# LayerNorm-SSM-MoE kernel: the projections of groups 2 to 7 are made from raw x in the opening, and LayerNorm 1 runs three groups ahead

## Chip, cores and metric

The kernel runs on one core of a Trainium2 chip. The metric is device time in microseconds (us), the median of several runs. One execution was recorded by the hardware profiler. Its five engines run in parallel and meet by semaphores: TensorE (PE), VectorE (DVE), ScalarE (ACT), GpSimd (POOL) and the DMA queue of SyncE (SP).

## What is computed

x has 16 batches of 256 tokens with 128 features. c gives six vectors per batch (shift, scale and gate for each half). The first half is a state-space model, the second a mixture of 64 experts of which 8 are chosen for each token. Cut to what matters:

```python
h = _layernorm(x) * (1 + ca) + sa
# attention half: only B and Delta come from h
B_t = einsum('bld,nd->bln', h, WB) + bB            # 64 states
Delta = softplus(einsum('bld,nd->bln', h, Wd) + bd)
dA = exp(A * Delta); dB = (dA - 1) / (A + EPS) * B_t
conv = cumprod(dA); Ct = [1, conv[:-1]]
s = cumsum(dB / (Ct + EPS)); Y = (Ct * Ct * s) @ Wo.T + bo
x = x + ga * Y
h = _layernorm(x) * (1 + cb) + sb
# ffn half: shared expert + 64 experts, top 8 by affinity + bias
x = x + gb * (silu(h @ Ws_up) @ Ws_down + sum_e cw[e] * silu(h @ W_up[e]) @ W_down[e])
```

## The kernel before

The 4096 tokens are worked in 8 groups of 512 (two batches, four tiles of 128 tokens). The expert products are the bulk of the work. Two experts make one chunk of 128 columns, so a group has 32 routed chunks and chunk 0 for the shared expert. Each chunk is two products of 128x128 by 128x512, and each of these is made of three matmuls of type fp32r, from operands that were split in a high and a low part: `up` (lines 1805, 1806, 1809) and `down` (lines 1821, 1822, 1827). Between them ACT takes the silu (line 627), DVE multiplies by the routing weight (`weigh`, line 1124), ACT rounds to the high part (`hi_part`, line 639) and POOL subtracts to get the low part (`lo_part`, line 511).

One `turn` is one pass over the 33 chunks of a group g. Its step j issues `up` of chunk j + 6 and `down` of chunk j, so the engines behind it have their distances fixed in steps. Into the same turn are put the small pieces of two other groups: of g + 1 the end of the first half, LayerNorm 2, the router and the output; of g + 2 LayerNorm 1, the projections, the step size and the state scan. At which step a piece stands is written by hand in tables, one for each engine (`PE_NEXT`, `PE_AHEAD`, `ACT_AHEAD`, `DVE_NEXT`, `DVE_AHEAD`). Every engine runs its own list in order, so a piece that waits holds up all that stands behind it on its engine. Turns 0 to 6 exist; turn 0 and turn 6 are written out, the middle ones are a loop. Turn 6 has no g + 2.

LayerNorm 1 and the projections of group g + 2 take this road in a turn: DVE `moments1_a`, `moments1_b`, `deviations1_a`, `deviations1_b` (mean, variance, and the reciprocal square root by three Newton steps, small operations that each wait for the one before); ACT `normalise1` (four tiles); PE `norm1` (four transposes, line 1638, step 8); ACT `norm1` (scale and shift to `h1T`); PE `project` (four products with 65 columns, line 1664, step 10), whose result holds B and the argument of the step size; ACT `step_size_and_B`. LayerNorm 2 of group g + 1 has the same chain on DVE (`deviations2_a`, `_b`, `_c`), then ACT `normalise2`, PE `norm2` (line 1638, step 13), ACT `norm2`, PE `affinities` (line 1718, step 14).

Ahead of turn 0 stands the opening. There the weights are loaded (SP), split in high and low parts (ACT `split`, `split_down`; POOL), groups 0 and 1 are taken through the first half, and group 0 through LayerNorm 2 and the router (`first_router`, POOL `masks`). PE has little to do there and issues idle transposes of the identity (`keep_busy`, `pulse`, line 1746). `spread_bo` copies the bias row of each batch to all partitions by matmuls, from which ACT fills `bo_rows`.

## Time and profile before

| | us |
|---|---|
| median of 3 runs | 451.07 |
| lowest and highest run | 450.31, 451.08 |
| profiled execution, its time | 449.65 |
| profiled execution, its span | 447.8 |

| engine | busy us | share of the span | instructions |
|---|---|---|---|
| PE | 438.2 | 98% | 2132 |
| DVE | 378.1 | 84% | 1145 |
| ACT | 371.9 | 83% | 746 |
| POOL | 376.7 | 84% | 308 |

The span is the time from the first to the last instruction of the recorded execution; its own time is 1.85 us longer. Busy is the time in which an engine had an instruction under way. A matmul's record is longer than its share of the array's time, since matmuls overlap; what one costs is the distance between the starts of its neighbours. A line such as `L1638 ... x4` is a run of four instructions shown as one. An fp32 matmul is shown as two records, an fp32 transpose and an fp32r matmul as one.

### The profile page before, as it was taken

How to read it: one execution, taken by the hardware profiler on the slowest of the kernel's cores; microseconds unless marked ns; L12 is line 12 of the kernel's file. 1: busy time of each engine (PE TensorE's matmuls, PEld its weight loads, DVE VectorE, ACT ScalarE, POOL GpSimd, SP SyncE). 2: the span in 40 equal slices, each digit the busy share in tenths (PEclk: the TensorE clock that was granted, in tenths of full speed). 3: DMA queues.
4: the chain of work that ended last, by engine and by line, in shares of the span. 5: the costliest groups of instructions: out<-in, count | busy, mean ns of one | idle time of the engine just before them, and what ended most of it. 6: DMA issues, size and time to landing. Idle time of an engine off the chain costs nothing.

```text
span 447.8 us, 9464 instructions
## 1 busy us (share of the span) xinstructions
PE 438.2 (98%) x2132; PEld 351.5 (78%) x2132; DVE 378.1 (84%) x1145; ACT 371.9 (83%) x746; POOL 376.7 (84%) x308
## 2 busy tenths in 40 slices
PE   8898999999999999999999999999999999999997
PEld 6686778877887788877887888877887878888885
DVE  6998887999889988999889988999889976845444
ACT  2758799777997889777987989788987979888884
POOL 2789897988799797988889797988889798879994
PEclk8899999999999999999999999999999999999999
DMA  7890395486754976468653966469762996389840
GB/s 178 181 268 3 91 246 145 108 199 179 209 146 112 229 195 191 105 177 209 188 164 90 247 191 175 128 161 226 182 169 82 241 246 171 102 190 235 229 128 23
DMA packets 45257, 75.45 MB, mean 168 GB/s; under 512 B 14496, under 2 KB 29104, under 8 KB 45232
## 3 DMA queue, kind: packets, MB, share of 16 engines
q1 hardware_dynamic: 42288, 74.37, 64.6%
q10 hardware_dynamic: 2944, 0.80, 0.8%
q8 instruction: 9, 0.15, 0.1%
q14 instruction: 16, 0.13, 0.1%
HBM read 72.00 MB, written 3.15 MB: 168 GB/s over the span
## 4 chain that ended last, share of the span: by engine, by line
PE 87%; SPq 5%; ACT 2%; DVE 2%; DMA 2%; issue 1%; POOL 1%; DVEq 0%; POOLq 0%; ACTq 0%
PE down_ps L1821 13%; PE down_ps L1827 13%; PE down_ps L1822 13%; PE up_ps L1805 12%; PE up_ps L1809 12%; PE up_ps L1806 12%; PE T_ps L1638 2%; DMA stage<-in_L_ffn_W_down 2%; PE Q_ps L1718 2%; SPq L305 1%; PE T_ps L1664 1%; PE Q_ps L1704 1%; SPq L326 1%; SPq L341 1%; PE T_ps L1789 1%
## 5 line engine op out<-in xcount | busy, mean ns | idle before, releaser
L511 POOL TENSOR_TENSOR g_lo<-g_ring,g_hi 128x512 fp32r<-128x512 f32 x254 | 327.2, 1316 | 42.1 <-ACT g_hi L639 40.0
L1124 DVE TENSOR_TENSOR g_ring<-up_ps,cw_b 128x512 f32<-128x512 f32 x248 | 163.1, 683 | 41.5 <-ACT up_ps L627 23.6
L639 ACT CAST g_hi<-g_ring 128x512 fp32r<-128x512 f32 x256 | 157.1, 614 | 21.4 <-PE down_ps L1827 12.0
L627 ACT ACTIVATE up_ps<-up_ps 128x512 f32<-128x512 f32 x248 | 145.1, 585 | 1.7
L1821 PE MATMUL down_ps<-g_hi,down_lo 128*128 128x512 f32 x256 | 105.9, 414 | 0.0
L1827 PE MATMUL down_ps<-g_lo,down_hi 128*128 128x512 f32 x256 | 101.2, 395 | 0.0
L1822 PE MATMUL down_ps<-g_hi,down_hi 128*128 128x512 f32 x256 | 101.1, 395 | 0.0
L1805 PE MATMUL up_ps<-h_hi,up_lo 128*128 128x512 f32 x249 | 98.9, 397 | 0.0
L1809 PE MATMUL up_ps<-h_lo,up_hi 128*128 128x512 f32 x249 | 98.2, 395 | 0.0
L1806 PE MATMUL up_ps<-h_hi,up_hi 128*128 128x512 f32 x249 | 98.1, 394 | 0.0
L1827 PEld LDWEIGHTS down_ps<-g_lo,down_hi 128*128 128x128 f32 x256 | 48.2, 188 | 11.6 <-POOL g_lo L511 0.3
L1805 PEld LDWEIGHTS up_ps<-h_hi,up_lo 128*128 128x128 f32 x249 | 46.9, 188 | 12.5 <-DVE g_ring L1124 1.6
L1821 PEld LDWEIGHTS down_ps<-g_hi,down_lo 128*128 128x128 f32 x256 | 48.3, 189 | 9.6
L1809 PEld LDWEIGHTS up_ps<-h_lo,up_hi 128*128 128x128 f32 x249 | 46.8, 188 | 11.0
L1822 PEld LDWEIGHTS down_ps<-g_hi,down_hi 128*128 128x128 f32 x256 | 48.4, 189 | 8.8
L1806 PEld LDWEIGHTS up_ps<-h_hi,up_hi 128*128 128x128 f32 x249 | 46.9, 188 | 10.7
L1746 PE MATMUL up_ps<-ident 128*128 128x128 f32 x105 | 16.3, 310 | 1.5 <-POOL minus_one L404 1.5
L1746 PEld LDWEIGHTS up_ps<-ident 128*128 128x128 f32 x105 | 13.9, 160 | 2.4 <-POOL minus_one L404 1.5
L469 POOL TENSOR_TENSOR down_lo<-stage,down_hi 128x1024 fp32r<-128x1024 f32 x4 | 9.5, 2370 | 4.0 <-DVE xn L853 2.2
L582 ACT ACTIVATE xn<-x_sb,ln 128x128 f32 (+1 forms) x28 | 11.5, 483 | 1.5 <-DVE ln L897 1.5
L625 ACT ACTIVATE T_ps<-T_ps 128x512 f32<-128x512 f32 x8 | 4.7, 582 | 9.6 <-PE T_ps L1796 9.6
L588 ACT ACTIVATE xn<-x_sb,ln 128x128 f32 (+1 forms) x28 | 11.5, 489 | 0.7 <-DVE ln L1037 0.7
(347 smaller groups left out, 537.4 us busy)
## 6 DMA issues: line engine op xcount, KB each, us to landing
cw_b<-cw_d SPq DMA_DIRECT2D x246, 256.0 KB, 4.2
stage<-in_L_ffn_W_down SPq DMA_DIRECT2D x4, 512.0 KB, 6.2
x_sb<-in_L_attn_x SPq DMA_DIRECT2D x7, 256.0 KB, 6.0
out<-out_sb SPq DMA_DIRECT2D x7, 256.0 KB, 4.1
stage<-in_L_ffn_W_up SPq DMA_DIRECT2D x6, 256.0 KB, 4.8
cw_d<-cw_T SPq DMA_DIRECT2D x16, 64.0 KB, 2.1
stage<-in_L_ffn_W_up ACTq DMA_DIRECT2D x2, 256.0 KB, 6.6
cw_b<-cw_d SPq DMA_DIRECT2D x4, 128.0 KB, 3.0
```

The lines of the kernel that those rows point to most:

```text
L511: nc.gpsimd.tensor_tensor(g_lo[:, half_slot(ch)], g_ring[:, place_of(ch)], g_hi[:, half_slot(ch)].bitcast(fp32), ALU.subtract).then_inc(lo ...
L582: nc.scalar.activation(xn1[:, t], x_sb[:, g, t], ACT.Identity, scale=ln1[:, 0, t:t + 1], bias=ln1[:, 1, t:t + 1]).then_inc(xn1_done, 1)
L627: nc.scalar.activation(up_ps[slot(ch)][:], up_ps[slot(ch)][:], ACT.Silu).then_inc(s_done, 1)
L639: nc.scalar.copy(g_hi[:, half_slot(ch)], g_ring[:, place_of(ch)]).then_inc(hi_done, 1)
L1124: nc.vector.tensor_tensor(g_ring[:, place_of(ch)], up_ps[slot(ch)][:], cw_b[:, q % SLOTS, place * GT:(place + 1) * GT], ALU.mult).then_inc ...
L1746: nc.tensor.transpose(bank[:, 0:P], ident[:], ident[:])
L1805: nc.tensor.matmul(u[:], up_lo[:, ch, :], h2_hi[:], start=True, stop=False)
L1806: middle = nc.tensor.matmul(u[:], up_hi[:, ch, :], h2_hi[:], start=False, stop=False)
L1809: nc.tensor.matmul(u[:], up_hi[:, ch, :], h2_lo[:], start=False, stop=True).then_inc(up_done, 1)
L1821: nc.tensor.matmul(down_ps[:], down_lo[:, ch - 1, :], g_hi[:, half_slot(ch)], start=False, stop=False)
L1822: nc.tensor.matmul(down_ps[:], down_hi[:, ch - 1, :], g_hi[:, half_slot(ch)], start=False, stop=False)
L1827: nc.tensor.matmul(down_ps[:], down_hi[:, ch - 1, :], g_lo[:, half_slot(ch)], start=False, stop=ch == NC - 1).then_inc(down_done, 1)
```

## The change

For groups 2 to 7 `norm1` and `project` leave the turns. LayerNorm is linear once its mean and deviation are known, so the product with the weights is made from raw x, with weights that are scaled by (1 + ca) of the batch and from which the mean over the features is taken out (`centred_W`, by a matmul with the matrix `centre`). Per group the opening gets four transposes of raw x (`turn_x`), a copy to SBUF (`hold_xT`), four products of 65 columns (`project_raw`) and a copy to `raw` (`hold_raw`). What the shift sa adds is held in `c_B` and `c_z`. The turns keep the scaling by the deviation: DVE `scaled_step` and ACT `scale_B`.

The moments of LayerNorm 1 are taken for group g + 3, and its chain and that of LayerNorm 2 are issued alternately at step 9 (`both_deviations`). POOL makes `centre` and the scaled weights. The bias rows of batches 4 to 15 go over DRAM (`bo_d`) and are not made by matmuls. x is loaded between the pieces of W_up, and three of the four splits of W_down come later, the last one in turn 0 on ACT and POOL.

```diff
         PE_NEXT = dict(state_out=4, norm2=13, affinities=14, route=24)
-        PE_AHEAD = dict(norm1=8, project_step=10, project_B=16, spread=19)
+        PE_AHEAD = dict(project_B=19, spread=19)
-        ACT_AHEAD = dict(output_weights=13, normalise1=6, norm1=7, step_size=10, rates=18)
+        ACT_AHEAD = dict(output_weights=13, scale_B=5, step_size=6, rates=20)
-        DVE_AHEAD = dict(moments1_a=4, moments1_b=4, deviations1_a=4, deviations1_b=4, step_size_a=12, step_size_b=12, ...
+        DVE_AHEAD = dict(moments1_a=4, moments1_b=4, deviations=9, step_size_a=12, step_size_b=12, ...
...
+            sync.dma_start(x_sb[:, 3], x_v[3]).then_inc(x_in[3], 16)
             for k in range(2, NP):
                 load_up(sync, k)
+                sync.dma_start(x_sb[:, k + 2], x_v[k + 2]).then_inc(x_in[k + 2], 16)
...
+            sync.wait_ge(gates_done, 1)
+            sync.dma_start(bo_d[4:BATCH].rearrange("b d -> d b"), mod[:, BOGA, 4:BATCH],
+                           allow_slow_non_contiguous=True).then_inc(bo_stored, 16)
-            for k in range(2, NP):
+            for k in range(1, NP):
                 load_down(k)
+            sync.wait_ge(bo_stored, 16)
+            sync.dma_start(bo_rows[:, 4:BATCH].rearrange("p b d -> p (b d)"),
+                           bo_d[4:BATCH].rearrange("(o b) d -> o (b d)", o=1).broadcast_to([P, RAW_B * D])).then_inc(bo_in, 16)
...
+            nc.gpsimd.tensor_scalar(centre, ident[:], -1.0 / D, None, ALU.add)
+            nc.gpsimd.tensor_tensor(scaled_W.rearrange("p (b n) -> p b n", n=N + 1),
+                                    WBd_T[:].unsqueeze(1).broadcast_to([P, RAW_B, N + 1]),
+                                    mod[:, CA, 4:BATCH].unsqueeze(2).broadcast_to([P, RAW_B, N + 1]),
+                                    ALU.mult).then_inc(scaled_done, 1)
...
+            def scale_B(g):
+                act.wait_ge(ln1_done, g + 1)
+                act.wait_ge(b_ps, g)
+                for t in range(TL):
+                    p = step_place(t)
+                    last = nc.scalar.activation(B_tok[:, p:p + 1], raw[:, bass.ds(g - 2, 1), p, 0:N], ACT.Copy,
+                                                scale=ln1[:, 0, t:t + 1])
...
+            def both_deviations(g):
+                settle()
+                dve.wait_ge(tok_done, g)
+                dve.wait_ge(sps_done, g + 2)
+                ln_mark[0] = ln2_mark[0] = chain["n"]
+                for k in range(12):
+                    deviation_step(k, (ln2_mark, v2, y2, a2, mv, ln2, ln2_done))
+                    if k < 11:
+                        deviation_step(k)
+                after(ln_mark[0])
+                scaled_step(g + 2, y1)
...
+            def turn_x(g):
+                pe.wait_ge(x_in[g], 16)
+                need(pe, xT_done, g - 3)
...
+                for t in range(TL):
+                    last = nc.tensor.transpose(raw_bank(g)[:, t * P:(t + 1) * P], x_sb[:, g, t], ident[:])
+                last.then_inc(xT_ps, 1)
+            def project_raw(g):
+                pe.wait_ge(xT_done, g - 1)
+                need(pe, raw_done, {3: 1, 4: 2, 6: 3}.get(g, 0))
+                for t in range(TL):
...
+                    last = nc.tensor.matmul(raw_out(g)[:, place * (N + 1):(place + 1) * (N + 1)], xT[g % 2][:, t * P:(t + 1) * P],
+                                            centred_W[:, b * (N + 1):(b + 1) * (N + 1)], start=True, stop=True)
...
-            keep_busy(BUSY[3], up_ps[1])
+            pe.wait_ge(scaled_done, 1)
+            constants(up_ps[1])
+            centre_weights(0, up_ps[1])
+            keep_busy(2, down_ps)
             spread(0)
...
-                    if not last and j == ahead["norm1"]:
-                        norm1(g + 2)
-                    if not last and j == ahead["project_step"]:
-                        project(g + 2)
```

PE in turn 0, steps 8 and 10, before the change. Each row is an instruction in program order: its line, the operation, what it writes from what it reads, its size; xn is the normalised x and h1T its scaled transpose.

```order
L1809 MATMUL up_ps<-h_lo,up_hi 128x512
L1638 MATMUL T_ps<-ident,xn 128x128 x4
L1821 MATMUL down_ps<-g_hi,down_lo 128x512
L1822 MATMUL down_ps<-g_hi,down_hi 128x512
L1827 MATMUL down_ps<-g_lo,down_hi 128x512
L1805 MATMUL up_ps<-h_hi,up_lo 128x512
...
L1664 MATMUL T_ps<-WBd_T,h1T 128x65 x4
L1821 MATMUL down_ps<-g_hi,down_lo 128x512
```

PE at the same place now (the lines are those of the changed kernel):

```order
L1927 MATMUL up_ps<-h_lo,up_hi 128x512
L1939 MATMUL down_ps<-g_hi,down_lo 128x512
L1940 MATMUL down_ps<-g_hi,down_hi 128x512
L1945 MATMUL down_ps<-g_lo,down_hi 128x512
L1923 MATMUL up_ps<-h_hi,up_lo 128x512
```

The four transposes and the four products are gone from the turn; nothing stands in their place.

ACT in the opening before, from the split of W_down's first piece to the modulation of LayerNorm 2 of group 0 (down_hi is a split, delta_b the rates of group 1, bo_rows and Wo_T are copies):

```order
L695 CAST down_hi<-stage 128x1024
L575 ACTIVATE delta_b<-down_ps,bBr,rA 128x256
L695 CAST down_hi<-stage 128x1024
L734 COPY bo_rows<-up_ps 128x512
L734 COPY bo_rows<-Q_ps 128x512
L734 COPY bo_rows<-T_ps 128x512
L736 COPY Wo_T<-up_ps 128x512
L737 COPY Wo_T<-up_ps 128x256
L673 ACTIVATE xn<-x_sb,ln 128x128 x2
L678 ACTIVATE h2T<-T_ps,mod 128x256
```

ACT at this place now (cw_b 128x512 is the turned x of `hold_xT`, raw 128x260 is `hold_raw`):

```order
L629 ACTIVATE delta_b<-down_ps,bBr,rA 128x256
L794 COPY raw<-up_ps 128x260
L749 CAST down_hi<-stage 128x1024
L809 COPY Wo_T<-up_ps 128x256
L789 COPY cw_b<-T_ps 128x512
L789 COPY cw_b<-Q_ps 128x512
L794 COPY raw<-up_ps 128x260
L789 COPY cw_b<-T_ps 128x512
L794 COPY raw<-up_ps 128x260
L727 ACTIVATE xn<-x_sb,ln 128x128 x2
L794 COPY raw<-up_ps 128x260
L732 ACTIVATE h2T<-T_ps,mod 128x256
```

One split of W_down and four copies have left the stretch, and copies for groups 3 to 6 stand in it.

## Rows read from the trace of the kernel before

**Rows 1.** The page: busy time of the engines, and TensorE's granted clock in 40 slices.
```profile
PE 438.2 (98%) x2132; PEld 351.5 (78%) x2132; DVE 378.1 (84%) x1145; ACT 371.9 (83%) x746; POOL 376.7 (84%) x308
PEclk8899999999999999999999999999999999999999
```

**Rows 2.** A stretch: us, busy of PE, PEld, DVE, ACT, POOL (instructions), PEclk, DMA share, GB/s.
```profile
75.00:100.00 25.00, 25.00 (x114) 19.90 (x112) 24.34 (x60) 20.58 (x42) 22.23 (x17) 1.00 0.65 160
```

**Rows 3.** Chain that ended last (start, us, what): chunk 0 of the last turns.
```profile
293.88 0.32 PE T_ps L1789
344.43 0.33 PE T_ps L1789
393.20 0.34 PE T_ps L1789
```

**Rows 4.** Timeline of PE in turn 2 (start, us, line, instruction), steps 8 and 10.
```profile
162.88 0.39 PE L1809 MATMUL up_ps<-h_lo,up_hi 128*128 128x512 f32 x1
163.11 0.60 PE L1638 MATMUL T_ps<-ident,xn 128*128 128x128 f32 x4
163.46 0.48 PE L1821 MATMUL down_ps<-g_hi,down_lo 128*128 128x512 f32 x1
163.78 0.39 PE L1822 MATMUL down_ps<-g_hi,down_hi 128*128 128x512 f32 x1
...
166.10 0.40 PE L1809 MATMUL up_ps<-h_lo,up_hi 128*128 128x512 f32 x1
166.33 1.00 PE L1664 MATMUL T_ps<-WBd_T,h1T 128*128 128x65 f32 x8
167.14 0.48 PE L1821 MATMUL down_ps<-g_hi,down_lo 128*128 128x512 f32 x1
167.46 0.39 PE L1822 MATMUL down_ps<-g_hi,down_hi 128*128 128x512 f32 x1
```

**Rows 5.** Timeline of DVE in turn 2, LayerNorm 2's chain: first, last, what follows.
```profile
166.83 0.16 DVE L863 TENSOR_SCALAR V_ps<-V_ps 128x4 f32<-128x4 f32 x1
...
169.03 0.16 DVE L1037 SCALAR_TENSOR_TENSOR ln<-V_ps,ln 128x4 f32<-128x4 f32 x1
169.22 1.89 DVE L1124 TENSOR_TENSOR g_ring<-up_ps,cw_b 128x512 f32<-128x512 f32 x3
```

**Rows 6.** Timeline of DVE in the opening, alternating chains: first and last pair.
```profile
29.45 0.24 DVE L1228 TENSOR_SCALAR V_ps<-V_ps 128x4 f32<-128x4 f32 x2
...
31.67 0.23 DVE L1238 SCALAR_TENSOR_TENSOR ln<-V_ps,ln 128x4 f32<-128x4 f32 x2
```

**Rows 7.** Timeline of PE in the opening, ahead of the spread of group 0.
```profile
11.35 1.12 PE L1682 MATMUL up_ps<-h1T,WBd_T 128*64 128x256 f32 x4
12.40 2.40 PE L1746 MATMUL up_ps<-ident 128*128 128x128 f32 x10
```

**Rows 8.** Timeline of ACT in the opening.
```profile
29.43 1.05 ACT L695 CAST down_hi<-stage 128x1024 fp32r<-128x1024 f32 x1 [3.00 <-DMA stage<-in_L_ffn_W_down]
30.38 0.58 ACT L734 COPY bo_rows<-up_ps 128x512 f32<-128x512 f32 x1
...
32.56 0.91 ACT L673 ACTIVATE xn<-x_sb,ln 128x128 f32<-128x128 f32 x2
```

**Rows 9.** Timeline of PE in turn 0, LayerNorm 2 and affinities of group 1.
```profile
70.81 0.66 PE L1638 MATMUL T_ps<-ident,xn 128*128 128x128 f32 x4
...
72.69 1.00 PE L1718 MATMUL Q_ps<-cent_T,h2T 128*128 128x64 f32 x8
```
**Rows 10.** Timeline of ACT there: the modulation between these two.
```profile
71.88 1.02 ACT L545 ACTIVATE h2T<-T_ps,mod 128x256 f32<-128x256 f32 x2
```

**Rows 11.** The page's groups (count, busy, mean ns): POOL's split of W_down.
```profile
L469 POOL TENSOR_TENSOR down_lo<-stage,down_hi 128x1024 fp32r<-128x1024 f32 x4 | 9.5, 2370 | 4.0 <-DVE xn L853 2.2
```

**Rows 12.** Waits of PE (us in total, times, longest): opening, the router's result.
```profile
PE Q_ps L1776 <- DVE cw L1096: 1.2, 1, 1.2
```

**Rows 13.** DMA issues (count, KB each, us to landing): the smallest strided load.
```profile
WBd_T<-in_L_attn_Wd ACTq DMA_DIRECT2D x1, 0.5 KB, 3.2
```

More of the change, by code:

```diff
@@ L178, in adaln_ssm_moe_kernel @@
         mv, mv1 = many(2, 2), many(6, 2)
+        bo_d = nc.dram_tensor("bo_d", [BATCH, D], fp32).ap()
         cw_d = nc.dram_tensor("cw_d", [G, 2 * NR, GT], fp32).ap()
@@ L562, in step_size, with next_step_size @@
                                      bias=minus_one[:, 0:1]).then_inc(sps_done, 1)
-            def step_size_and_B(g):
-                both = T_ps[:, 0:TL * (N + 1)].rearrange("p (t k) -> p t k", k=N + 1)
-                step_size(g, z=both[:, :, N])
+            def scale_B(g):
+                act.wait_ge(ln1_done, g + 1)
                 act.wait_ge(b_ps, g)
-                nc.scalar.copy(B_tok[:], both[:, :, 0:N]).then_inc(tok_done, 1)
+                for t in range(TL):
+                    p = step_place(t)
+                    last = nc.scalar.activation(B_tok[:, p:p + 1], raw[:, bass.ds(g - 2, 1), p, 0:N], ACT.Copy,
+                                                scale=ln1[:, 0, t:t + 1])
+                last.then_inc(tok_done, 1)
+            def next_step_size(g):
+                act.wait_ge(ln1_done, g + 1)
+                for k, f in ((1, ACT.Abs), (0, ACT.Relu)):
+                    for half in range(2):
+                        last = nc.scalar.activation(sp[:, k, half:TL:2], ln1[:, 1, half:TL:2], f,
+                                                    bias=c_z[:, bass.ds(2 * g + half, 1)])
+                    if k == 1:
+                        last.then_inc(z_done, 1)
+                act.wait_ge(z_done, g + 1)
+                nc.scalar.activation(sp[:, 2], sp[:, 1], ACT.Silu, scale=-1.0, bias=minus_one[:, 0:1]).then_inc(sps_done, 1)
             def rates(g, bank=Q_ps, dst=None):
@@ L1900, in _ @@
             up_first(0, 0)
+            project_raw(7)
             up_last(0, 0)
-            for ch in range(1, 4):
-                up(0, ch)
+            up(0, 1)
+            pe.wait_ge(raw_done, G - 2)
+            up(0, 2)
+            pe.wait_ge(wT_done, 4)
+            up(0, 3)
             pe.wait_ge(dve_own, beats[15])
@@ L1937, in turn @@
                     if j == following["norm2"]:
-                        norm2(g + 1, not last)
+                        norm2(g + 1)
                     if j == following["affinities"]:
@@ L1942, in turn @@
                         route(g + 1)
-                    if not last and j == ahead["norm1"]:
-                        norm1(g + 2)
-                    if not last and j == ahead["project_step"]:
-                        project(g + 2)
                     if not last and j == ahead["project_B"]:
```

206 lines of the change are left out of this document (131 added, 75 removed).

## The prediction

> **What bounds the kernel now.** I read the page first: PE is busy 98% of the span, the three others 83 or 84% [rows 1]. Such shares mix stages, so I looked at stretches next. In a stretch of 25 us inside the turns PE is busy 25.00 of 25.00 us at the full clock, DVE 24.34, POOL 22.23 and ACT 20.58 [rows 2]. Then the chain that ended last: it meets chunk 0 of the last turns at 293.88, 344.43 and 393.20 us, so turn 5 costs 50.55 us and turn 6, which has no group g + 2 to prepare, 48.77 us [rows 3]. The turns are a row of matmuls without gaps. What leaves that row shortens the time one for one, as long as no other engine comes too late for the earlier PE. The opening is another case: PE fills it with idle transposes, and there the path runs over DVE, ACT and POOL.
>
> **What leaves the turns on PE.** Two fp32r matmuls without a guest start 0.23 us apart (162.88 to 163.11, where the next instruction's issue begins). With the four transposes of `norm1` between them the distance is 163.46 - 162.88 = 0.58 us, and the matmul after comes 0.32 us later instead of 0.23: 0.35 + 0.09 = 0.44 us. With the four products of `project` it is 167.14 - 166.10 = 1.04 us, so 0.81 + 0.09 = 0.90 us [rows 4]. Together 1.34 us a group. A check by another view: turn 6 lacks these and two pairs of transposes; 50.55 - 48.77 = 1.78 us leaves 0.44 for the two pairs, 0.22 each, half of the price of four transposes [rows 3, 4]. It fits. Groups 2 to 7 belong to turns 0 to 5: 6 x 1.34 = 8.04 us. Turn 0 is a case of its own, below; turns 1 to 5 give 6.70 us.
>
> **Do the others keep up in turns 1 to 5?** PE would reach step 13 1.34 us earlier, so each engine needs to be as much earlier there. ACT loses eight passes (`normalise1` four of 128x128, `norm1` two of 128x256, the copy of B) and gets four small ones for B and two more tiny ones; of the size of [rows 8, 10] the removed ones are 1.6 + 1.0 + 0.3 us and the added ones about 1.1, so ACT wins some 1.8 us, more than PE. DVE keeps its operations but issues the two chains alternately. Chain 2 alone takes 169.03 + 0.16 - 166.83 = 2.36 us for 12 operations [rows 5]; in the opening, where both chains already alternate, 12 pairs take 31.67 + 0.23 - 29.45 = 2.45 us [rows 6]. So DVE does in 2.45 us what took 4.7, and wins 2.2 us a turn, in one block no longer than the old one. Queued behind that block are `weigh` of the next chunks, of which DVE then runs three at once [rows 5], and PE needs them four chunks later. The block's start moves earlier with what went from step 4. The wait for `tok_done` and `sps_done` ahead of it is for ACT's steps 5 and 6, three steps before: nothing. POOL's work in the turns is unchanged: 22.23 of 25 us [rows 2] becomes 22.23 of 24.3, still under PE. I take nothing lost, with 0 to 0.7 us a turn as bounds: the upper one is half of the gain, given back at `norm2` or `affinities`.
>
> **Turn 0.** Here LayerNorm 2 of group 1 is tight: its transposes start at 70.81 and the affinities at 72.69 us [rows 9], and ACT's modulation, which the affinities read, ends at 72.90 [rows 10]. So `affinities` follows ACT, not PE. The changed turn 0 takes `normalise1`, `norm1` and the step size from ACT, but puts the last split of W_down at step 12, between `normalise2` and that modulation; such a split costs ACT 1.05 us [rows 8], about what the step size and B took there. DVE gets the moments of group 3 ahead of the same LayerNorm, 1.3 us by the count of its operations, and saves nothing by alternation, since turn 0 had one chain only. So the modulation ends about when it did, and PE waits for it with what it saved. POOL gets 2.37 us for the same split [rows 11] at step 14; it has some 2 us in hand there. I take 0.3 us of gain for turn 0; the ends are 1.34 us of gain and 1.0 us of loss.
>
> **The opening: ahead of the router.** Two places matter. First the spread of group 0, on which DVE's decay chain waits. PE loses eight of ten idle transposes there; ten take 2.40 us, since the clock is at the lower level, 1.2 GHz: in the turns four took 0.44 us, 0.11 each, against 0.24 here [rows 4, 7]. That is 1.9 us removed. Added are three small products and one of 390 columns. Two fp32 products of 256 columns took 1.12 us [rows 7]; the one of 390 is between that and 1.5 times that, 1.1 to 1.7 us, and the small ones are 0.5 to 1.4 us by the same rows. Sum: -0.3 to +1.2 us; I take +0.3, near the lower end, because the halves overlap in the row. POOL must have made the scaled weights by then, a product of 780 columns; it idled there, and ends about when PE asks.
>
> Second, ACT up to LayerNorm 2 of group 0. Out of that stretch go a split of W_down (1.05 us, and with it ACT's wait of 3.00 us for that piece's DMA), three copies of the bias and one of 512 columns, 0.48 us each by their starts [rows 8]: 3.0 us of work and 3.0 us of wait. In come `hold_xT` for groups 2 to 6 (5 x 0.5), `hold_raw` for 2 to 5 (4 x 0.35), two copies of centred weights (0.9) and two constants (0.4): 5.2 us. Against 6.0 us it fits, with 0.8 us over. But each copy waits for PE and PE for each copy, in turns, which the sum doesn't hold. DVE's chain ends at 31.90 [rows 6] and ACT started at 32.56 [rows 8], so 0.66 us could be won as well as lost. In PE's queue, the products for groups 2 and 3 stand ahead of the spread of group 1 and of `state_out(0)`, on which DVE's residual waits: about 0.2 to 0.5 us late. I take +0.1 here, bounds -0.6 to +2.
>
> Third, behind the router ACT has one more split and one more copy among the silus; PE waited 1.2 us for the weights there [rows 12], which covers it. Opening in all: +0.4 us, bounds -0.9 to +3.
>
> **The small store.** `bo_d` is written in pieces of four bytes, 12 x 128 of them, ahead of three pieces of W_down. The nearest row is the load of Wd, 128 pieces of four bytes, 3.2 us to landing [rows 13]; taken twelve times in its part above an empty transfer it could be 5 us or more. The splits that read these pieces now stand after the silus, some 10 us later than the first of them did, and the bias rows are read in turn 0. I cost it at nothing. The Trainium skill ("DMA: Bandwidth & Descriptors", rules for kernel authors) says that a last dimension that isn't contiguous is lowered to one descriptor per element and should be rearranged. The sum would be the same by it unless the queue is held over 10 us; no row here has a store of this kind.
>
> **The sum.** -6.70 (turns 1 to 5) - 0.3 (turn 0) + 0.4 (opening) = -6.6 us. From the profiled execution's 449.65 us that is 443.05. The median of the runs stands 1.42 us above that execution, so the runs should be at 444.5 us.
>
> **Rivals.**
> - *The opening costs more.* The ping-pong of ACT and PE has ten hand-overs; at 0.3 us each not hidden it is 3 us. For it: DVE, ACT and PE all stand close there [rows 6, 8]. Time: 444.5 + 2.6, about 447.
> - *The turns give back half.* ACT or DVE becomes what PE waits for at step 13 or 14: 5 x 0.67 = 3.4 us, about 448. For it: DVE's 24.34 of 25 us [rows 2]. Against it: DVE and ACT both lose more work than PE.
> - *All is won.* Turn 0 gives its 1.34 us and the opening gains 0.6: 444.5 - 1.0 - 1.0 = 442.5. Against it: ACT's modulation in turn 0 [rows 10].
> - *The clock falls in the opening.* 61 idle transposes or more kept PE busy there, and most are gone. The granted clock was 8 tenths in the first slices and 9 or more after [rows 1]. If PE is at 1.2 GHz up to the router, its nine early chunks take 0.7 us more each, 6.3 us, of which 1.2 are covered [rows 12], and the transposes and affinities on the path about 1 us: +6.1 us, so 450.6, no change. Real work in their place speaks against it. The Trainium skill ("TensorE: Matmul & The Clock Gate", part 1) says that the throttled state is the default one and that activity releases it, which makes the idle transposes worth something; the trace agrees in that the early ones ran at the lower clock, 0.24 us each [rows 7].
> - *Slower.* The alternation doesn't overlap in the loop, where each wait value is computed first: 24 operations then take 4.7 us in one block at step 9, with `weigh` behind it. PE used up about 0.9 us of slack after the old block; the new one is 2.3 us longer, so PE loses 1.4 us more than it did, plus the gain of 1.34: +1.5 us a turn over before. Five turns: 451.07 + 7.5 + 0.1, about 458.6. It decides from about 0.27 us a pair on; the opening's pairs took 0.20 [rows 6].
> - The change may not do what it says only in turn 0; the instruction order shows the removed matmuls gone from every turn.
>
> **How the numbers follow.** Forecast (443.3 to 446) 0.52; opening 0.17; turns give back 0.11; all won 0.09; clock 0.05; slower 0.04; something unforeseen of similar size 0.02. Within 0.2% (0.9 us, about what a measurement here can tell) lies the clock's case. Faster 0.89, same 0.05, slower 0.06. The range that holds 8 in 10 reaches from 442.6 up into the two rivals above: 448.3. The likeliest case alone has 443.3 to 446.
>
> **What will show it.** Turns 1 to 5 in the chain: chunk 0 every 49.2 us, and turn 6 at 48.8 as before. On PE, no wait for T_ps or Q_ps at steps 13 and 14 in the loop. In turn 0, a wait of PE for ACT's h2T of about 1 us. In the opening, chunk 1's `down` at most 0.5 us later than now, a granted clock of full level from the router on. On DVE, 12 pairs in about 2.45 us in the loop. I am wrong if turns stay at 50 us or more, or if the opening has grown by over 2 us.

## The result: 1.9% slower

The changed kernel takes 458.68 us (median of 3 runs, 456.14 to 460.56), the one before 451.07: ratio 1.0188 [1.0158, 1.0217]. The number behind a time is its ratio to the kernel before, measured beside it, with its 95% interval. Run again beside the experiments below it was 1.0157 [1.0117, 1.0196]. I had forecast 444.5 and a range to 448.3. Medians and ranges are of all runs, but a ratio leaves out the slow ones, those more than 1.5% above the fastest run of their kernel.

The page of the changed kernel, to be read against [rows 1] (the last line: DMA queue, packets, MB, share):

```profile
PE 440.1 (96%) x2058; PEld 349.1 (76%) x2058; DVE 377.9 (82%) x1145; ACT 370.2 (81%) x753; POOL 377.5 (82%) x310
PEclk8697998999999999999999999999999999999999
q14 instruction: 32, 0.26, 0.2%
```

PE is busy longer than before, 440.1 us against 438.2, with 74 matmuls fewer in the records: a part of them ran at the lower clock (6 and 7 tenths in early slices, where [rows 1] has 9). And a line that I had not looked at: the queue that brings instructions to the engines carried 32 packets. The kernel before had half of that:

```profile
q14 instruction: 16, 0.13, 0.1%
```

Where the time went, by the start of PE's first `up` of each group (the matmul of [rows 3], here by the timeline, which begins it 0.0 to 0.2 us ahead of the chain; all in us, from one profiled run each):

```
kernel                  opening turn0  turn1  turn2  turn3  turn4  turn5  turn6  last   span
before                   35.48  54.80  51.06  50.89  50.93  50.56  50.55  48.77  54.76  447.8
changed                  39.75  58.75  52.18  51.28  51.29  52.14  49.23  48.75  55.43  458.8
forecast                 35.9   54.5   49.2   49.2   49.2   49.2   49.2   48.8   54.8
```

Turn 5 is what I forecast for turns 1 to 5. It is also the one that the changed kernel has written out behind DVE's loop, and it has less to do: as there is no group 8, it has no moments of LayerNorm 1, no chain of it and no `scaled_step`. Turns 1 to 4, which run in the loop, the opening and turn 0 are each longer than before. So three places had to be explained, and a first look at each gave a suspect.

**The loop.** DVE in the changed kernel, at the end of turn 1 and the start of turn 2, and PE behind it (timeline: start, us, line, instruction, idle before and what ended it):

```profile
164.59 0.68 DVE L1215 TENSOR_TENSOR out_sb<-x_sb,T_ps 128x512 f32<-128x512 f32 x1
165.19 0.68 DVE L1202 TENSOR_TENSOR g_ring<-up_ps,cw_b 128x512 f32<-128x512 f32 x1
169.09 1.29 DVE L1202 TENSOR_TENSOR g_ring<-up_ps,cw_b 128x512 f32<-128x512 f32 x2 [3.22 <-issue]
...
169.84 0.50 PE L1923 MATMUL up_ps<-h_hi,up_lo 128*128 128x512 f32 x1 [0.70 <-DVE g_ring L1202]
```

"issue" means that DVE waited for nothing that the profile shows. Nothing stands between the two `weigh` but the loop's jump back. The kernel before at the same place:

```profile
155.26 0.68 DVE L1137 TENSOR_TENSOR out_sb<-x_sb,T_ps 128x512 f32<-128x512 f32 x1
155.85 1.88 DVE L1124 TENSOR_TENSOR g_ring<-up_ps,cw_b 128x512 f32<-128x512 f32 x3
```

No gap. The times of the packets fit: before, no instruction packet moves from 140 to 360 us, so what the loops need seems to have stayed in the engines; in the changed kernel about five come in each of DVE's passes.

The block of the two chains is not what failed. In turn 2 of the changed kernel it took 2.52 us, from its first operation to the end of its last:

```profile
176.73 0.22 DVE L1306 TENSOR_SCALAR V_ps<-V_ps 128x4 f32<-128x4 f32 x2
...
179.09 0.16 DVE L1316 SCALAR_TENSOR_TENSOR ln<-V_ps,ln 128x4 f32<-128x4 f32 x1
```

**The opening.** The rows of the stretches (columns as in [rows 2]), and what stood at the pause:

```profile
28.00:34.00 6.00, 5.68 (x50) 4.92 (x49) 5.14 (x41) 4.27 (x9) 4.55 (x2) 1.00 0.66 35
36.00:38.00 2.00, 0.00 (x0) 0.00 (x0) 0.00 (x0) 0.25 (x1) 0.00 (x0) 1.00 0.50 38
40.00:46.00 6.00, 6.00 (x19) 5.04 (x20) 4.69 (x20) 4.18 (x10) 4.99 (x7) 0.50 0.93 299
```
```profile
35.36 0.60 PE L1775 MATMUL up_ps<-ident,x_sb 128*128 128x128 f32 x4
37.75 0.38 ACT L794 COPY raw<-up_ps 128x260 f32<-128x260 f32 x1 [2.61 <-remote]
38.74 1.25 PE L1836 MATMUL Q_ps<-cent_T,h2T 128*128 128x64 f32 x8 [2.78 <-ACT h2T L732]
```

The kernel before in the first of these stretches:

```profile
28.00:34.00 6.00, 5.86 (x50) 5.23 (x48) 5.19 (x42) 4.09 (x9) 3.82 (x3) 1.00 0.89 231
```

The queues move 35 GB/s where the kernel before had 231, and the suspect is the small store. From 36.0 to 37.7 us no engine works. After PE's wait of 2.78 us its clock is granted at 0.50, the level of 1.2 GHz, from 39.6 to 46.4 us. In the table most of that belongs to turn 0, which begins at 39.75.

**Turn 0.** DVE's h_lo for group 1, which PE's first chunk needs:

```profile
98.47 3.78 DVE L1182 TENSOR_TENSOR h_lo<-h2T,h_hi 128x512 fp32r<-128x512 f32 x1 [0.22 <-ACT h_hi L668]
```

In every turn of the kernel before this operation took 0.68 to 0.81 us. Its result is needed by the third matmul of group 1's chunk 0, so in the table a wait for it counts to turn 1. Turn 0 itself has two other burdens in this profile. The clock was at 0.50 in it once more, for 3.4 us from 77.1 us on, behind a wait of PE of 1.88 us for g_ring. And the products for group 7 (`project_raw`, line 1784) stand between the second and the third matmul of its chunk 0:

```profile
40.75 1.80 PE L1784 MATMUL up_ps<-cw_b 128*128 128x65 f32 x8
```

### The profile page after: what moved, and what is told of

Same layout as the page of the kernel before. It is cut to its first block, busy times and chain, and to the rows that moved or that the text cites. A ratio compares the mean times of both kernels' runs of the same rounds, so it can differ in the third digit from the quotient of the medians.

```text
span 458.8 us, 9215 instructions
## 1 busy us (share of the span) xinstructions
PE 440.1 (96%) x2058; PEld 349.1 (76%) x2058; DVE 377.9 (82%) x1145; ACT 370.2 (81%) x753; POOL 377.5 (82%) x310
## 4 chain that ended last, share of the span: by engine, by line
PE 64%; DVE 13%; issue 8%; ACT 6%; DMA 4%; SPq 1%; DVEq 1%; POOL 1%; another core or an unknown queue 1%; ACTq 0%; POOLq 0%
PE up_ps L1923 9%; PE up_ps L1924 9%; PE down_ps L1939 9%; PE up_ps L1927 9%; PE down_ps L1945 9%; PE down_ps L1940 9%; DVE g_ring L1202 4%; DMA cw_b<-cw_d 3%; PE Q_ps L1836 2%; ACT up_ps L681 1%; PE T_ps L1734 1%; PE up_ps L1784 1%; DVE h_lo L1182 1%; DMA cw_d<-cw_T 1%; ACT g_hi L693 1%
## 5 line engine op out<-in xcount | busy, mean ns | idle before, releaser
L1923 PE MATMUL up_ps<-h_hi,up_lo 128*128 128x512 f32 x249 | 101.0, 406 | 6.6 <-DVE g_ring L1202 6.5
L1939 PE MATMUL down_ps<-g_hi,down_lo 128*128 128x512 f32 x256 | 104.7, 409 | 0.0
L1924 PE MATMUL up_ps<-h_hi,up_hi 128*128 128x512 f32 x249 | 99.3, 399 | 0.0
L642 ACT ACTIVATE xn<-x_sb,ln 128x128 f32 (+1 forms) x28 | 11.6, 484 | 3.0 <-DVE ln L1316 3.0
L1836 PEld LDWEIGHTS Q_ps<-cent_T,h2T 128*128 128x128 f32 x64 | 8.4, 193 | 3.7 <-ACT h2T L732 3.0
L1836 PE MATMUL Q_ps<-cent_T,h2T 128*128 128x64 f32 x64 | 8.2, 272 | 2.8 <-ACT h2T L732 2.8
L490 POOL TENSOR_TENSOR up_lo<-stage,up_hi 128x1024 fp32r<-128x1024 f32 x4 | 9.4, 2363 | 1.7 <-ACT up_hi L756 1.7
## 6 DMA issues: line engine op xcount, KB each, us to landing
stage<-in_L_ffn_W_down SPq DMA_DIRECT2D x4, 512.0 KB, 15.8
```

The lines of the kernel that those rows point to most:

```text
L642: nc.scalar.activation(xn2[:, t], x_sb[:, g, t], ACT.Identity, scale=ln2[:, 0, t:t + 1], bias=ln2[:, 1, t:t + 1]).then_inc(xn2_done, 1)
L1836: last = nc.tensor.matmul(Q_ps[:, t * E:(t + 1) * E], h2T[:, t * P:(t + 1) * P], cent_T[:], start=True, stop=True)
L1923: nc.tensor.matmul(u[:], up_lo[:, ch, :], h2_hi[:], start=True, stop=False)
L1924: middle = nc.tensor.matmul(u[:], up_hi[:, ch, :], h2_hi[:], start=False, stop=False)
L1939: nc.tensor.matmul(down_ps[:], down_lo[:, ch - 1, :], g_hi[:, half_slot(ch)], start=False, stop=False)
```

## Experiments on the loop's code and the small store

In the compiled program the loop of DVE has 287 instructions before and 289 now, and it begins 26 instructions later, since more stands ahead of it. So its size had hardly changed, but its place had. Two kernels moved it and nothing else; two more moved the store.

Code moved (48 instructions in the changed kernel, 29 in the kernel before):

```
+        shift = sb("shift", [P, 48])
...
+            for k in range(48):
+                nc.vector.memset(shift[:, k:k + 1], 0.0)
```

Late store:

```
+            for k in range(1, NP):
+                load_down(k)
             sync.wait_ge(gates_done, 1)
             sync.dma_start(bo_d[4:BATCH].rearrange("b d -> d b"), mod[:, BOGA, 4:BATCH], ...
-            for k in range(1, NP):
-                load_down(k)
```

> The changed kernel with 48 one-element memsets of 128x1 put ahead of all of DVE's work, where DVE waits 3.5 us for the first x anyway. They compute nothing; they only move the code of DVE's loop 48 instructions on. Theory 'where the loop's code lies': DVE stood idle for 3.2 to 4.6 us right behind the loop's jump back, five blocks of instructions of 8 KB were fetched in each pass, and before the change none was; the same 289 instructions lie across one block more than there is room for. Moved, the loop fits again: instruction blocks fall from 32 to about 16, the gap behind the jump goes, turns 1 to 4 fall from 52.2, 51.3, 51.2 and 52.2 us to 49.2 each, and the time from 458.7 to 448.6 us. Rival 'the longer code itself' (interleaved chains with their register work, or the turn written out behind the loop): the blocks stay near 32, the gap stays, time 458.7.

Measured: 453.88 us, ratio to before 1.0080 [1.0049, 1.0111]. That is half of the 10 us that I had expected of it: turns 1 to 4 took 50.01, 50.57, 49.63 and 50.89 us and not 49.2. But there are 18 packets of instructions, and the gap is gone:

```profile
q14 instruction: 18, 0.15, 0.1%
```
```profile
159.93 0.68 DVE L1218 TENSOR_TENSOR out_sb<-x_sb,T_ps 128x512 f32<-128x512 f32 x1
160.52 1.88 DVE L1205 TENSOR_TENSOR g_ring<-up_ps,cw_b 128x512 f32<-128x512 f32 x3
```

> The kernel before with 29 such memsets ahead of DVE's work, so that its loop of 287 instructions ends 2 instructions further than the changed kernel's does. Theory 'where the code lies': it now spans the same blocks as the changed one; each jump back costs DVE 3 to 4.6 us, blocks rise from 16 to about 36, turns 2 to 5 grow by 1 to 2 us each (before has less of DVE to spare, so rather 2), time 451.1 + 4 to 9, about 457. Rival 'the longer code itself': nothing changes, 451.1 and 16 blocks.

Measured: 470.16 us, ratio 1.0431 [1.0397, 1.0466]. 29 operations of 0.06 us that compute nothing cost the kernel before 20 us, three times as much as the 6 us that I had expected. Its turns 1 to 5 took 51.5, 56.3, 54.6, 56.6 and 57.9 us:

```profile
q14 instruction: 36, 0.29, 0.2%
```
```profile
212.02 0.68 DVE L1140 TENSOR_TENSOR out_sb<-x_sb,T_ps 128x512 f32<-128x512 f32 x1
212.61 0.69 DVE L1127 TENSOR_TENSOR g_ring<-up_ps,cw_b 128x512 f32<-128x512 f32 x1
216.26 1.29 DVE L1127 TENSOR_TENSOR g_ring<-up_ps,cw_b 128x512 f32<-128x512 f32 x2 [2.96 <-issue]
...
218.65 0.68 DVE L879 BATCH_NORM_STATS2 stats<-x_sb 128x6 f32 x3 [0.89 <-issue]
```

PE waited 14.5 us for `weigh`, in seven waits:

```profile
PE up_ps L1808 <- DVE g_ring L1127: 14.5, 7, 3.1
```

The 20 us are not these waits alone. Three of them ended at 167.07, 278.11 and 334.63 us, after 2.77, 3.09 and 2.98 us, and near the end of each PE's clock fell to 0.50: from 166.8 us on for 3.4 us, from 279.4 for 3.4 and from 334.0 for 6.8. That is in turns 2, 4 and 5.

These two runs settle that the place of the loop counts: the same loop, at two places in DVE's code, with and without a fetch in each pass. It is not the memsets, which did the changed kernel good and the one before harm, and it is not the length. The Trainium skill ("Runtime: NRT & Kernel Launch", Instruction fetch mechanics) says that instructions are fetched ahead in sequence, and that a taken branch to a page outside a window of two pages has to wait for its fetch. The traces agree: the stall stands right behind the jump (2.96 us in the row above, 3.22 in the changed kernel), and only in the kernels in which packets come in each pass. That the loop lies there across more blocks than stay in the engine is my reading of it; the runs show the places and the packets.

> The changed kernel with the store of the bias rows in pieces of four bytes moved behind the three loads of W_down that it stood ahead of. Theory 'small store': it held the queues to 12 to 65 GB/s from 27 to 41 us, and the pause of 1.7 us in which all four engines stood (36.0 to 37.7) and the fall of the clock to 1.2 GHz for 7 us behind it hang on it: chunk 0 of group 0 falls from 39.8 to about 37 us, and the chunks behind it run at 0.23 us a matmul instead of 0.43; time 458.7 - 3 to 5 = about 454.5. Rival 'the store is hidden': W_down and the bias rows land at other times, but the pause, the clock and the time stay: 458.7.

Measured: 455.19 us (451.56 to 458.60), ratio 1.0101 [1.0067, 1.0135]. The same stretches in this kernel:

```profile
28.00:34.00 6.00, 5.68 (x49) 5.02 (x45) 5.77 (x44) 4.55 (x11) 3.43 (x2) 1.00 0.99 222
36.00:38.00 2.00, 2.00 (x15) 1.83 (x15) 1.91 (x15) 1.50 (x5) 1.68 (x2) 1.00 0.02 4
```

The queues are back at 222 GB/s, the pause is gone, chunk 0 of group 0 starts at 36.03 us. It looked like a proof for the store, but the next run says otherwise.

> Both: DVE's code moved by 48 instructions and the store behind the loads. If both theories hold and add, 458.7 - 10 - 4 = 444.5 to 446; if only the code's place matters 448.6; if only the store 454.5; if neither 458.7.

Measured: 452.77 us, ratio 1.0081 [1.0050, 1.0112]: the same as with the code moved alone. The two don't add, and neither brings the kernel below the one before. In the profiles chunk 0 of group 0 does come earlier, at 36.16 us against 38.96 with the code moved alone, but turn 1 takes 52.47 us against 50.01. More was missing. This kernel's turns 2 to 5 took 50.10, 49.66, 49.66 and 49.07 us, so the loop was nearly mended; turn 0 with 56.26 and turn 1 with 52.47 were not. The end of turn 0 in it:

```profile
83.61 12.55 POOL L548 TENSOR_TENSOR g_lo<-g_ring,g_hi 128x512 fp32r<-128x512 f32 x10
```
```profile
92.40 4.30 DVE L1185 TENSOR_TENSOR h_lo<-h2T,h_hi 128x512 fp32r<-128x512 f32 x1
...
96.75 0.50 PE L1917 MATMUL T_ps<-h_lo,up_hi 128*128 128x512 f32 x1 [1.78 <-DVE h_lo L1185]
```

h_lo ends at 96.70, when POOL's ten operations in a row have ended at 96.16. It reads two operands from SBUF. DVE's `weigh`, of the same size and with one operand in PSUM, took 0.63 to 0.70 us throughout the changed kernel.

## Experiments on turn 0

POOL ran ten in a row because it was behind: the last split of W_down takes 2.4 us of it at step 14, after it had idled 2.7 us at step 13. In the next kernel the split stands in that gap. The second takes LayerNorm 1 of group 3 out of DVE's way, the third has both edits, and the fourth adds idle transposes in the opening to the third. In the three kernels with LayerNorm 1 late (the second to the fourth below) the chain's scratch in PSUM is also written by the router's steps that now stand between its pieces, so group 3's scale and step size are not the reference's.

```
-        ACT_LAST_SPLIT, POOL_LAST_SPLIT = 12, 14
+        ACT_LAST_SPLIT, POOL_LAST_SPLIT = 11, 12
```

> The kernel with DVE's code moved and the late store, and in turn 0 the last split of W_down two steps earlier: ACT's half at step 11 in place of 12 (where ACT waited 1.7 us for LayerNorm 2's result), POOL's half at step 12 in place of 14 (where POOL waited 2.7 us for ACT). Theory 'POOL backlog': POOL then ran ten g_lo in a row from 83.6 to 96.2 us and DVE's h_lo, at 92.40, whose operands both lie in SBUF, took 4.30 us instead of 0.68, for which PE waited 1.8 us, and more behind it. With the split in the gap POOL is 2.4 us further on: h_lo near 0.7 to 1.3 us, turn 0 falls from 56.3 to about 55 and turn 1 from 52.5 to about 50 us; time 452.8 - 3 = about 449.8. Rival 'h_lo is long for another reason' (late by the clock or a DMA): h_lo stays over 3 us and the time at 452.8.

Measured: 449.14 us (444.30 to 451.79), ratio 0.9949 [0.9910, 0.9988]. h_lo took 1.53 us, turn 0 55.57 and turn 1 50.61, as expected. But turn 2 took 51.84 us in this profile, and the runs spread over 7.5 us. The place in turn 2:

```profile
165.52 7.54 POOL L548 TENSOR_TENSOR g_lo<-g_ring,g_hi 128x512 fp32r<-128x512 f32 x6
```
```profile
170.66 0.16 DVE L1319 SCALAR_TENSOR_TENSOR ln<-V_ps,ln 128x4 f32<-128x4 f32 x1
170.90 2.18 DVE L976 TENSOR_TENSOR ln<-raw,ln 128x4 f32<-128x4 f32 x1
...
173.00 1.87 DVE L1205 TENSOR_TENSOR g_ring<-up_ps,cw_b 128x512 f32<-128x512 f32 x3
173.73 0.50 PE L1926 MATMUL up_ps<-h_hi,up_lo 128*128 128x512 f32 x1 [1.53 <-DVE g_ring L1205]
```

Two operations of one size, 128x4, one behind the other: 0.16 us and 2.18 us. The first is a step of the old chain, with its scratch in PSUM (V_ps). The second is the change's own `scaled_step`, raw times scale, both in SBUF; it ends at 173.08, POOL's train at 173.06. The changed kernel has this product too, and there it took 0.22 to 1.06 us in its five turns. It is the only operation that the change adds to DVE's block, and I had costed it with "DVE keeps its operations".

> The kernel with DVE's code moved and the late store, and in turn 0 alone LayerNorm 1 of group 3 taken out from ahead of LayerNorm 2 of group 1: its moments at step 14 in place of 8, its chain by itself in four pieces at steps 17, 19, 20 and 22 in place of interleaved at step 10. Theory 'DVE ahead of LayerNorm 2': ACT waited 1.7 us for LayerNorm 2's result and PE 2.0 us for g_ring in turn 0; both shrink, turn 0 falls from 56.3 to about 54.5 and the time to about 451. Rival 'DVE has no room later either': the 3.7 us come back as waits in steps 14 to 22 or at the state, turn 0 stays at 56, time 452.8 or more.

```
-            turn(0, DVE_TURN0, ahead=dict(DVE_AHEAD, moments1_a=8, moments1_b=8, deviations=10))
+            turn(0, DVE_TURN0, ahead=dict(DVE_AHEAD, moments1_a=14, moments1_b=14, deviations=None))
+                    if isinstance(g, int) and g == 0 and j in LONE:
+                        lone_deviations(g + 1, LONE.index(j))
```

The chain stands at steps 17, 19, 20 and 22 (LONE).

Measured: 451.59 us, ratio 1.0034 [1.0009, 1.0060], turn 0 56.87 us. It is between the two theories: the time fell by about 2 us by the ratios (1.0081 to 1.0034), but turn 0, which was to shrink, didn't.

> Both edits of turn 0 together. If both theories hold, turn 0 costs about 53.5 and turn 1 about 50 us, time 448 or less, so below the kernel before on this chip; if only the backlog counts 449.8; if neither 452.8.

Measured: 451.41 us, ratio 1.0012 [0.9981, 1.0043]. That is 2.3 us above the split alone by the medians, and not the 448 or less of the theory; LayerNorm 1 late is no gain. In the profiled run turn 0 took 60.30 us, with PE's clock at 0.50 for 3.4 us from 78.4 us on.

> As the one before, with 22 idle transposes of 128x128 put back where PE waits in the opening: 4 behind turn_x(5), 6 ahead of LayerNorm 2's transposes, 12 while it waits for h2T. Theory 'the clock falls by chance in the opening': profiled runs showed 1.2 GHz at 39 to 46 us in one kernel and at 24 to 28 us in another, and the timed runs of the changed kernels spread over 4 to 7 us where the kernel before spreads over 1.7; with the transposes the spread falls below 3 us and the median by 1 to 2 us against the one before. Rival 'the spread comes from the turns': same median and same spread.

```
             turn_x(7)
+            keep_busy(12, Q_ps)
             affinities(0)
```

These are 12 of 22; four more stand behind `turn_x(5)` and six ahead of LayerNorm 2's transposes.

Measured: 451.82 us (448.79 to 454.60), ratio 1.0042 [1.0012, 1.0072]: neither the median nor the spread fell. The profiled run came to chunk 0 only at 39.59 us. The idle transposes at these places do not take the spread away.

## The product that reads two operands from SBUF

```
+                    if k == 10:
+                        after(ln_mark[0])
+                        mark(nc.vector.scalar_tensor_tensor(v1, a1, 1.5, y1, ALU.add, ALU.mult))
                     if k < 11:
                         deviation_step(k)
                 after(ln_mark[0])
-                scaled_step(g + 2, y1)
+                scaled_step(g + 2, v1)
```

> The kernel with DVE's code moved, the late store and the split in the gap; in turns 0 to 4 the new product of the step size's raw column with LayerNorm 1's scale (128x4) takes its scale from PSUM in place of SBUF: one more tiny operation of DVE writes the scale there too. Theory 'two operands in SBUF beside POOL': that product, 0.15 us in the opening, took 0.74 to 2.18 us in the turns and ended where an operation of POOL ended, and PE waited 0.3 to 2.0 us for the g_ring behind it; other tiny ones beside it, which have an operand in PSUM, took 0.16. From PSUM it takes 0.16 us in every turn, turns 1 to 4 are 49.4 us each without outliers of 50.6 and 51.8, the spread of 7 us between runs falls to about 3 and the median from 449.1 to about 446. Rival 'it waits for something else' (the chain, the fetch of instructions): it stays at 0.7 to 2.2 us and the time at 449.

Measured: 445.48 us (443.93 to 447.18), ratio 0.9907 [0.9880, 0.9933]. The product (count, shortest/median/longest in ns) is at 0.16 us in every turn:

```profile
L976 DVE TENSOR_TENSOR ln<-raw,V_ps x5: 158/160/160, 70.5 to 268.4; 128x4 f32<-128x4 f32 x5
```

Turns 1 to 5 took 50.25, 49.55, 49.10, 49.09 and 49.14 us, and the spread fell from 7.5 to 3.3 us. This kernel computes all that the reference asks for, and is faster than both the one before, by 0.9%, and the changed one. It is the mended kernel of what follows: code moved, store late, split in the gap, scale from PSUM. By the medians one operation more on DVE made it faster; what that is worth is looked at below. The Trainium skill ("SBUF — State Buffer", Who interferes with whom) states the rule: a DVE instruction with two SBUF inputs contends with a GpSimd instruction that reads SBUF, and one with at most one does not. The traces agree, 2.18 against 0.16 us, and the rule speaks against this change; it should have been weighed in the prediction.

```
-            turn(0, DVE_TURN0, ahead=dict(DVE_AHEAD, moments1_a=8, moments1_b=8, deviations=10))
+            turn(0, DVE_TURN0, ahead=dict(DVE_AHEAD, moments1_a=14, moments1_b=14, deviations=None))
+                    if isinstance(g, int) and g == 0 and j in (15, 16, 17):
+                        lone_deviations(g + 1, j)
```

> As the one before, and in turn 0 alone LayerNorm 1 of group 3 behind LayerNorm 2 of group 1: moments at step 14 in place of 8, its chain by itself at steps 15 to 17. Theory 'DVE ahead of LayerNorm 2': PE's wait of 2.0 us for g_ring in turn 0 goes, turn 0 falls from 55.6 to about 54 us and the time by 1.5 us against the one before. Rival 'it only moves': the earlier try with the chain at steps 17 to 22 left turn 0 at 56.9 us; then turn 0 and the time are as in the one before.

Measured: 446.69 us, ratio 0.9936 [0.9919, 0.9954]; turn 0 57.75 us, two more than without. Here the chain's scratch is not touched, and all is computed. The theory is out, and the rival that it only moves was too mild: PE's waits for g_ring in turn 0 sum to 3.1 us against 1.9 without.

```
-            keep_busy(2, down_ps)
+            keep_busy(8, down_ps)
             spread(0)
```

> As the first of this call, with 8 in place of 2 idle transposes ahead of the spread of group 0. Theory 'the clock rises late': PE came to the full clock at 16 to 19.5 us in the changed kernels and at 14.7 in the one before; with more idle transposes it rises earlier and chunk 0 of group 0 comes up to 1 us earlier. Rival 'PE is the path there': six idle transposes at the lower clock are 1.4 us more in front of the spread on which DVE waits; chunk 0 comes about 1 us later and the time is 1 us longer.

Measured: 445.42 us, ratio 0.9908 [0.9885, 0.9931]: no change, chunk 0 at 36.92 against 37.24 us in the profiled runs. Neither theory's 1 us is seen.

## How the loss divides

The changed kernel once more, and the mended one with one mending undone at a time.

> The changed kernel itself once more, on the same chip as the three beside it. It was 1.9% slower than before, and the same here, about 458.7 us; the four causes together should be worth its distance to the mended kernel, some 12 us. If its place on another chip made part of the loss, it is nearer than that.

Measured: 457.28 us (454.82 to 461.89). The way to the mended kernel is 11.8 us. On another chip the loss is the same within the intervals, so I see no part of it that the chip made.

> The mended kernel (DVE's code moved, late store, split in the gap, scale from PSUM; 445.5 us) with the store of the bias rows back ahead of W_down's pieces 1 to 3. Theory 'small store': the queues fall to a tenth for 12 us in the opening, chunk 0 of group 0 comes 1 to 3 us later and the time is 447.5 to 448.5. Rival 'the store is hidden', for which speaks that the late store gave nothing to the kernel with its code moved (ratios 1.0080 and 1.0081): 445.5 within 0.3%.

Measured: 445.47 us (444.01 to 452.67), ratio 0.9894 [0.9859, 0.9930]. The stretch shows that the store does what I saw first, 31 GB/s. The median shows no cost, with an interval of 1.6 us to either side. But the theory was not all wrong: chunk 0 of group 0 came at 38.46 us in this profile against 37.24 with the store late. The row:

```profile
28.00:34.00 6.00, 5.10 (x44) 4.20 (x42) 5.13 (x40) 3.83 (x8) 4.43 (x2) 1.00 0.40 31
```

> The mended kernel without the 48 memsets ahead of DVE's work: its loop lies across the same instructions as that of the changed kernel, two further. Theory 'where the loop's code lies': over 30 blocks of instructions fetched, turns 1 to 4 at 51 to 52 us in place of 49.1 to 50.2, time 445.5 + 7 to 10 = about 454. If the gap behind the jump had come from waiting on POOL or on the store, it stays at 446.

Measured: 451.72 us (449.22 to 457.47), ratio 1.0032 [1.0014, 1.0050]: 6.2 us lost. Turns 1 to 4 are back at 50.48, 50.76, 52.36 and 51.29 us, turn 5 stays at 49.17. Less than the 7 to 10 us that I had expected. Turn 5 stands behind the loop. The packets, and DVE's waits in front of `weigh`:

```profile
q14 instruction: 32, 0.26, 0.2%
```
```profile
DVE g_ring L1202 <- issue: 7.2, 4, 4.9
```

> The mended kernel with the last split of W_down back at steps 12 and 14 of turn 0. Theory 'POOL backlog': DVE's h_lo at the end of turn 0 goes from 1.5 us back to over 3 us, PE waits for it, time 447.5 to 448.5. Rival 'only the new product mattered': h_lo is long but the time stays at 445.5 within 0.3%.

Measured: 447.79 us, ratio 0.9954 [0.9938, 0.9971]: 2.3 us lost. h_lo is long again, and PE waits for it (waits: us in total, times, longest):

```profile
L1185 DVE TENSOR_TENSOR h_lo<-h2T,h_hi x7: 680/681/4305, 92.4 to 389.4; 128x512 fp32r<-128x512 f32 x7
```
```profile
PE T_ps L1920 <- DVE h_lo L1185: 1.8, 1, 1.8
```

Medians together, each minus 445.48 us:

```
undone in the mended kernel (445.48 us)          time     cost
place of the loop's code                         451.72    6.2
scale from PSUM                                  449.14    3.7
split of W_down in POOL's gap                    447.79    2.3
late store                                       445.47    0.0
sum 12.2; measured between changed and mended kernel: 457.28 - 445.48 = 11.8
```

These kernels were measured in three sets of runs. The ratios to the kernel before, which was run in each set, take that out. By them the four costs are 5.6, 1.9, 2.1 and -0.6 us, in sum 9.0 us, against 11.3 us between the changed and the mended kernel. So some 2 us are not divided. Only the place of the code and the split are clear of the intervals; those of the scale (0.9910 to 0.9988 and 0.9880 to 0.9933) overlap. That the product is stretched by POOL rests on its duration, not on this difference. The split's cost lies where h_lo's wait counts: turn 1 took 52.12 us with the split late and 50.25 in the mended kernel, turn 0 56.12 and 55.55.

What stays open is the pause at 36 us. In both profiled runs in which the store was early and the code unmoved ACT waited there for a copy, 2.61 us and, in the second run of the changed kernel, 1.2 us. The profile names `remote` as what ended these waits, a semaphore's update whose source it doesn't know; in no other run does a wait so marked stand there. In the second run the pause was not one of all engines, and the clock didn't fall behind it. Instruction packets came later with the early store: the two that fall in this stretch at 38 to 43 us, code moved or not, against 31 to 38 with the late one. That the engines waited for instructions behind the store's pieces would fit, but no run shows it.

## Why the prediction was wrong, step by step

- **What leaves the turns on PE: 1.34 us a group.** Right, for the turns in which nothing else got in the way. With all mended, turns 2 to 5 take 49.1 to 49.6 us against 50.6 to 50.9 before, and turn 1 50.25 against 51.07. That is 1.3 to 1.8 us less in turns 2 to 5. I forecast 49.2 for each, from turn 5's 50.55; the sum's 6.70 us stands for 49.5 on average. Turn 5 had 49.23 in the changed kernel at once, but it has less work on DVE.
- **"DVE keeps its operations", "I take nothing lost".** This step failed, and it is the main one. DVE did win by the alternation: in turn 2 of the changed kernel the two chains took 2.52 us together, as shown above, where I had 2.45 from [rows 6]. But the block also got `scaled_step`, with both operands in SBUF beside a POOL that is busy 22.23 of 25 us [rows 2]: 0.2 to 2.2 us where I had counted nothing. And the price of the turns was not in the operations alone: DVE's loop, 26 instructions further on, was fetched anew in each pass. Undone in the mended kernel, the place cost 5.6 to 6.2 us and the scale 1.9 to 3.7. The bound of 0.7 us a turn came from halving the gain, with no row behind it.
- **Turn 0: -0.3, bounds -1.34 to +1.0.** Measured +3.95 in the first profile and +1.8 in the second, +0.75 with all mended. I had given POOL "some 2 us in hand" for the split. It had 2.7 us, but ahead of the step at which the split was put, and the backlog struck DVE's h_lo, not PE's g_lo, with its wait in turn 1 (2.1 to 2.3 us in all). The first profile's turn 0 holds most of two stretches at the lower clock, 6.8 and 3.4 us, the second's one of 3.4. The sum also had no term for the products of group 7, which stand in turn 0 now: 0.80 us by their starts in the second profile (38.89 to 39.69), where PE before waited 0.44 us for h_lo. DVE's 1.3 us of moments ahead of LayerNorm 2 were seen, their effect was not: PE waited 1.5 to 2.0 us for g_ring there, in mended kernels too.
- **Opening: +0.4, bounds -0.9 to +3.** Measured +4.3 and +2.9, and +1.8 with all mended; in the other kernels with the late store +0.6 to +1.9, once (with the idle transposes) +4.1. The term was too small by 1.4 us with all mended and by 3.9 at the worst. The four profiles with the early store have +2.9 to +4.3, so the store is part of it. What makes the rest no run shows; the ping-pong of ACT and PE, to which I had given about as much, was not tested.
- **The small store: nothing.** It held the queues far longer than the 5 us or more of the estimate, for some 10 to 12 us, and W_down's pieces landed in 15.8 us (median) where before it was 6.2. In the mended kernel the median shows no cost, as forecast, within 1.6 us, though chunk 0 came 1.2 us later. In the changed kernel, where the code was unmoved, taking it away gave 455.19 us against 457.28 and 458.68 in its two sets, ratio 1.0101 against 1.0157 and 1.0188: 2.5 to 3.9 us, of which only the second is clear of the intervals. With the code moved the same edit gave nothing (1.0080 and 1.0081). So this term, put at nothing, may have been worth something in the changed kernel; what it did there is the open point above.
- **The rivals.** The clock did fall, in the first profile from 39.6 to 46.4 us, so that about four of the early chunks ran at 0.43 us a matmul. That is part of what the clock's rival had, for fewer chunks, and the second profile doesn't have it; it can be part of the spread. The "slower" rival gave 458.6 us, 0.1 from the result, by a mechanism that did not occur: in the loop the two chains overlapped, at 0.22 us a pair, under the 0.27 from which that rival decides. A number that fits is no evidence for its story. The forecast's 0.89 for faster rested on PE, DVE and ACT's work alone, and none of my cases held a cost that grows from where code or operands lie. Even with all mended the gain is 0.93%, 4.2 us, and not 6.6: in its profile the opening is 1.4, turn 0 1.1 and turn 1 0.5 us above what I had forecast for them.

## What to carry over

An operation that is moved or added on DVE is costed by where its operands lie, not by its size: with two in SBUF it ended here, in most cases, only when POOL's operation beside it did. One more tiny operation, 0.16 us in each of five turns, kept an operand in PSUM and by the medians gave back 1.9 to 3.7 us. And after each change to a kernel with loops, read the packets of the instruction queue: here a count that doubled, 16 to 32, went with a loop that was fetched in each pass, and moving it by 48 instructions was worth about as much as the change itself was forecast to gain.

## What the runs showed of the hardware

- A loop of 287 to 290 instructions on DVE ran without fetches at the place that it has in the kernel before, and 74 or 75 instructions further on. It was fetched anew in each pass where it began 26, 27 or 29 instructions further on. The price was 0.2 to 3.3 us a turn in the mended kernel, and 0.4 to 7.3 us in the kernel before, where in three of five turns PE's clock also fell.
- A 128x512 subtraction on DVE with two SBUF operands took 0.68 us where it began with POOL idle or between operations, even if POOL's next one began inside it. Beside ten POOL operations in a row it took up to 4.30 us. A 128x4 product took 0.15 us and up to 2.20 us, mostly until the POOL operation under way ended.
- With a store of 1536 pieces of four bytes under way the queues moved about 30 GB/s for some 10 to 12 us, where with the store late they moved 222 GB/s.
